# A recommender tower on one core: another layout for replicated field tiles, another first block, two waits moved

## The edit

- A tile of `x0_rep` held two neighbouring fields, 2t in partitions 0 to 63 and 2t+1 in 64 to 127. It now holds field t in partitions 0 to 31 and 96 to 127, and field 20+t in 32 to 95 (the last tile one field twice). So the tiles of one partition lie one after another in DRAM, and four tiles are one run of 8 KB. A group of four tiles is loaded by three DMAs (64, 32 and 32 partitions) where it was two of 64; the weights' rows are ordered to fit.
- The five shifted tiles of layer 0 are one DMA with runs of 10 KB, where it was five DMAs with runs of 2 KB; their pairs are dealt out anew.
- Columns of a chunk are ordered by half-dimension, sample, dimension in the half, where they were by dimension, sample. ScalarE's copies of turned blocks, VectorE's sum over the dimensions and the stores follow that order.
- The first block is turned by eight transposes of 20 rows in two PSUM buffers for each chunk, where it was two of 80 rows in one; ScalarE copies in two steps; the stores write runs of 1 KB, where it was 128 bytes. The turns of the third and fourth chunk are placed later.
- Ids of a block are loaded one block earlier, and the first three at the start. The wait for the stored result of a turn is moved from the turn's end to just ahead of the next result.

```diff
@@ -31,11 +31,14 @@
 
 SHIFTS_0, LAST_0, SHORT_0 = 5, 5, 6
 
+
 TILES, SHORT_K = 20, 19
 RING_X = 32
 
-AGAIN = 24
-X0_ROWS = 1 + FIELDS + AGAIN
+INNER = slice(32, 96)
+
+AGAIN = 20
+X0_ROWS = 1 + FIELDS + 29
 
 GROUPS = {
     0: [((LAST_0, SHORT_0), OWN), ((0, 1), SHARED), ((2, 3), WHOLE), ((4,), WHOLE)],
@@ -134,7 +136,7 @@
 FIRST = Section([(0, 0), (1, 0)] + steps_of([1]), plain=True)
 LOOP = Section(steps_of(range(2, 2 + STEPS)))
 
-FIRST_TURNS, FIRST_TURNS_AT = {0: 1, 3: 2, 6: 3}, {0: 1, 5: 2, 9: 3}
+FIRST_TURNS, FIRST_TURNS_AT = {0: 1, 3: 2, 8: 3}, {0: 1, 5: 2, 13: 3}
 LAST = Section(steps_of(range(2, STEPS)) + [(2, STEPS - 1)])
 assert len(LOOP.groups) % P_RING == 0 and LOOP.splits % HI_RING == 0
 
@@ -232,7 +234,8 @@
 
         h1 = sb("h1", [128, TOP1 // 128, TOP_ROWS])
         x0_sb = h1[0:2 * FIELDS].rearrange("p a b -> p (a b)")
-        first_x0_sb = h1[0:HALF_GATHERS * DIM].rearrange("p c (f g b) -> p c f g b", f=4, g=2)
+
+        first_x0_sb = [h1[32 * c:32 * c + 2 * FIRST_GATHERS].rearrange("p a b -> p (a b)") for c in range(PER_BLOCK)]
         h2 = sb("h2", [128, TOP2 // 128, TOP_ROWS])
         eye_sb = sb("eye_sb", [128, 128])
 
@@ -244,7 +247,7 @@
 
 
         own, own_last = x1, spare[:, 0, :]
-        turned, first_turned = spare, spare[0:HALF_GATHERS * DIM, 1, :]
+        turned, first_turned = spare, [spare[0:2 * FIRST_GATHERS, 1, :], x2[0:2 * FIRST_GATHERS, :]]
         top_a = spare[:].rearrange("p a (m n) -> p (a m) n", n=TOP_ROWS)
         top_b, top_c = top_a[:, 0:2, :], top_a[0:1, 2, :]
 
@@ -265,7 +268,7 @@
         gathered = [sem(f"gathered{r}") for r in range(2)]
         turned_ready, turned_taken, x0_stored = sem("turned_ready"), sem("turned_taken"), sem("x0_stored")
         own_loaded, own_last_loaded = sem("own_loaded"), sem("own_last_loaded")
-        shifts_loaded = [sem(f"shifts_loaded{r}") for r in range(3)]
+        shifts_loaded = sem("shifts_loaded")
         last_loaded = sem("last_loaded")
         own_ready, own_last_ready = sem("own_ready"), sem("own_last_ready")
         x0_loaded = [[sem(f"x0_loaded{r}_{k}") for k in range(5)] for r in range(2)]
@@ -293,6 +296,20 @@
 
             return 16 * FIELDS * n if r == 1 else FIRST_ROWS + 16 * FIELDS * (n - 1)
 
+        def fields_from(chunk, field, outer, inner, n=1):
+
+            base = x0_dram[bass.ds(chunk, 1), 1 + field:2 + field, :]
+            return bass.AP(base.tensor, base.offset, [[outer[0] * COLS, outer[1]],
+                                                      [inner[0] * COLS, inner[1]], [1, n * COLS]])
+
+        def tiles_to(tensor, rows, at, n):
+            return tensor[rows, at:at + n, :].rearrange("p t c -> p (t c)")
+
+        def used(section, j, rel, tiles):
+
+            groups = section.find(2, rel).groups
+            return Counts(section, j).groups + max(g.n for g in groups if set(g.tiles) & set(tiles)) + 1
+
         block = ctx.enter_context(nc.Block())
 
         @block.sync
@@ -304,7 +321,8 @@
                 sp.dma_start(first_ids[32 * f:32 * (f + 1), :, none:],
                              ids[0:ROWS, FIRST_GATHERS * f - 1 + none:FIRST_GATHERS * (f + 1) - 1]
                              .rearrange("(c b) i -> b c i", c=PER_BLOCK)).then_inc(first_ids_loaded, 16)
-            sp.dma_start(ids_sb[:, 1, :], ids[ROWS:2 * ROWS, :]).then_inc(ids_loaded[1], 16)
+            for b in (1, 2):
+                sp.dma_start(ids_sb[:, b % 2, :], ids[b * ROWS:(b + 1) * ROWS, :]).then_inc(ids_loaded[b % 2], 16)
             for dst, src in ((raw_direct, w0), (raw_mirror, w0_mirror), (w_plain[:, n_plain_0:, :], w12_plain),
                              (raw_own[:, n_own_0:, :], w12_own), (w_whole[:, n_whole_0:, :], w12_whole)):
                 sp.dma_start(dst, src).then_inc(weights_loaded, 16)
@@ -313,12 +331,6 @@
                 sp.wait_ge(gathered[r], before)
                 sp.sem_inc(waited, 1)
                 sp.dma_start(ids_sb[:, r, :], ids[bass.ds(b * ROWS, ROWS), :]).then_inc(ids_loaded[r], 16)
-
-            def fields_from(chunk, field, outer, inner):
-
-                base = x0_dram[bass.ds(chunk, 1), 1 + field:2 + field, :]
-                return bass.AP(base.tensor, base.offset, [[outer[0] * COLS, outer[1]],
-                                                          [inner[0] * COLS, inner[1]], [1, COLS]])
 
             def store_x0(b):
                 sp.wait_ge(turned_taken, TURNS * (b + 1))
@@ -333,19 +345,18 @@
             def store_first_x0(c):
 
                 if c < PER_BLOCK - 1:
-                    sp.wait_ge(first_turned_taken, c + 1)
+                    sp.wait_ge(first_turned_taken, TURNS * (c + 1))
                     signal = first_stored[c]
                 else:
                     sp.wait_ge(turned_taken, TURNS)
                     signal = x0_stored
                 sp.sem_inc(waited, 1)
-                halves = first_x0_sb.rearrange("p c f g b -> p c (f g) b")
+                fours = first_x0_sb[c].rearrange("p (f n) -> p f n", f=4)
                 base = x0_dram[c:c + 1, 0:1, :]
-                for row, p, half, n in ((0, 0, 0, 8), (FIELDS + HALF_GATHERS, 0, 1, 4), (FIELDS + 1, DIM, 0, 1)):
-                    rows = HALF_GATHERS * DIM - p
+                for row, p, four, n in ((0, 0, 0, 4), (FIELDS + 1, 2, 0, 1), (FIELDS + FIRST_GATHERS, 0, 1, 2)):
                     to = bass.AP(base.tensor, base.offset + row * COLS,
-                                 [[SAMPLES, rows], [HALF_GATHERS * COLS, n], [1, SAMPLES]])
-                    sp.dma_start(to, halves[p:, c, half:half + n, :]).then_inc(signal, 16)
+                                 [[COLS // 2, 2 * FIRST_GATHERS - p], [FIRST_GATHERS * COLS, n], [1, COLS // 2]])
+                    sp.dma_start(to, fours[p:, four:four + n, :]).then_inc(signal, 16)
 
             def load_layer0(section, j, rel):
 
@@ -369,9 +380,8 @@
                     sp.dma_start(shifts[32 * r:32 * (r + 1), SHORT_0, :],
                                  fields_from(c, 48, (1, 4), (1, 8))).then_inc(last_loaded, 16)
                 sp.dma_start(own_sb[:], fields_from(c, 0, (1, 32), (0, 4))).then_inc(own_loaded, 16)
-                for t in range(SHIFTS_0):
-                    sp.dma_start(shifts[:, t, :], fields_from(c, 4 * t, (1, 32), (1, 4))
-                                 ).then_inc(shifts_loaded[t // 2], 16)
+                sp.dma_start(tiles_to(shifts, slice(0, 128), 0, SHIFTS_0),
+                             fields_from(c, 0, (1, 32), (SHIFTS_0, 4), SHIFTS_0)).then_inc(shifts_loaded, 16)
 
             def load_x0(section, j, rel, k, before):
 
@@ -380,19 +390,15 @@
                     sp.sem_inc(waited, 1)
                 c = Counts(section, j).chunk + rel
                 at, loaded = x_slot(rel, 4 * k), x0_loaded[rel % 2][k]
-                sp.dma_start(x0_rep[0:KEPT, at:at + 4, :],
-                             fields_from(c, 8 * k, (0, KEPT), (2, 4))).then_inc(loaded, 16)
+
                 n = 3 if k == 4 else 4
-                sp.dma_start(x0_rep[KEPT:128, at:at + n, :],
-                             fields_from(c, 8 * k + 1, (0, KEPT), (2, n))).then_inc(loaded, 16)
+                for rows, field in ((INNER, TILES), (slice(0, INNER.start), 0), (slice(INNER.stop, 128), 0)):
+                    sp.dma_start(tiles_to(x0_rep, rows, at, n),
+                                 fields_from(c, field + 4 * k, (0, rows.stop - rows.start), (0, 1), n)
+                                 ).then_inc(loaded, 16)
                 if k == 4:
-                    sp.dma_start(x0_rep[KEPT:128, at + 3, :],
-                                 fields_from(c, FIELDS - 1, (0, KEPT), (0, 1))).then_inc(loaded, 16)
-
-            def used(section, j, rel, tiles):
-
-                groups = section.find(2, rel).groups
-                return Counts(section, j).groups + max(g.n for g in groups if set(g.tiles) & set(tiles)) + 1
+                    sp.dma_start(x0_rep[:, at + 3, :],
+                                 fields_from(c, SHORT_K, (0, 2), (0, KEPT))).then_inc(loaded, 16)
 
             for dst, src in ((eye_sb[:], eye), (bias_sb[:, 0:1], bias0), (bias_sb[:, 1:2], bias1),
                              (bias_sb[:, 2:3], bias2), (row0_sb[:], row0)):
@@ -416,10 +422,11 @@
             store_first_x0(3)
 
             def step_loads(section, j, rel):
-                if section is LOOP and rel % PER_BLOCK == 2:
-
-                    r = rel // PER_BLOCK % 2
-                    load_ids(2 * j + 2 + r, r, gathered_in(r, j + 1))
+                if section is LOOP and rel == 4:
+                    load_ids(2 * j + 3, 1, gathered_in(1, j + 1))
+                if section is LOOP and rel == 8:
+
+                    load_ids(2 * j + 4, 0, gathered_in(0, j + 2))
                 final = section is LAST and rel == STEPS - 1
                 if not final:
                     load_layer0(section, j, rel + 1)
@@ -559,8 +566,8 @@
                 at = rel % STEPS * SAMPLES
                 nc.vector.tensor_reduce(
```

(65 more changed lines are left out.)

## The computation

```python
def _L0_rec_ref(inputs, w0, w1, w2, b0, b1, b2):
    x0 = inputs                                   # [2048, 39, 16]
    xk = inputs
    direct = []
    for idx, (W, b) in enumerate([(w0, b0), (w1, b1), (w2, b2)]):
        z = jnp.einsum('bhd,bkd,hks->bsd', x0, xk, W) + b[None, :, None]   # s = 128
        z = jax.nn.relu(z)
        if idx != 2:
            half = z.shape[1] // 2
            xk = z[:, :half, :]
            direct.append(z[:, half:, :])
        else:
            direct.append(z)
    return jnp.sum(jnp.concatenate(direct, axis=1), axis=-1)

e = jnp.stack([tbl_0[ids[:, 0]], ..., tbl_38[ids[:, 38]]], axis=1)
z = _L0_rec_ref(e, ...)
h = jnp.concatenate([z, dense_ctx], axis=1)
h = jnp.maximum(h @ W_top1 + b_top1, 0.0)         # 272 -> 512
h = jnp.maximum(h @ W_top2 + b_top2, 0.0)         # 512 -> 256
y = h @ W_top3                                    # 256 -> 1
```

## Where the time went without the edit

| | before |
|---|---|
| median of 3 runs (lowest to highest) | 2550.03 us (2545.73 to 2551.78) |
| profiled execution, its own time | 2548.28 us |
| span in the profile | 2546.5 us |
| TensorE matmul busy (PE) | 2432.9 us, 96% |
| VectorE busy (DVE) | 2124.7 us, 83% |
| GpSimd busy (POOL) | 1932.9 us, 76% |
| ScalarE busy (ACT) | 1192.2 us, 47% |
| DMA packets, volume, mean rate | 295893, 507.69 MB, 199 GB/s |
| share of 16 DMA engines for the packets of the queue of SyncE | 82.0% |

### Profiler output for the unedited kernel

One profiled execution on the slowest core, in us unless ns is written; L12 is line 12 of the kernel. 1 busy time (PEld: TensorE's weight loads), 2 busy tenths in 40 slices (PEclk: granted clock), 3 DMA queues, 4 the chain that ended last, 5 costly groups with the idle time before them and its releaser, 6 DMA issues.

```text
span 2546.5 us, 31591 instructions
## 1 busy us (share of the span) xinstructions
PE 2432.9 (96%) x7748; PEld 1445.1 (57%) x7748; DVE 2124.7 (83%) x1994; ACT 1192.2 (47%) x1422; POOL 1932.9 (76%) x1208
## 2 busy tenths in 40 slices
PE   3899999999999999999999999999999999999998
PEld 1356555555555555555555556655566555566564
DVE  3689887898978988799887898888897888878993
ACT  1155454454444455445454554454544554444552
POOL 7588886887868878688877888878886887865652
PEclk9899999999999999999999999999999999999998
DMA  7889997988979989788887888969988789879980
GB/s 203 207 213 212 207 213 165 219 209 202 224 168 214 222 205 213 179 209 207 219 209 182 211 210 205 223 161 223 220 207 192 194 214 208 208 175 223 213 188 0
DMA packets 295893, 507.69 MB, mean 199 GB/s; under 512 B 39371, under 2 KB 57195, under 8 KB 295419
## 3 DMA queue, kind: packets, MB, share of 16 engines
q1 hardware_dynamic: 275659, 500.06, 82.0%
q0 software_dynamic: 20000, 5.16, 1.8%
q10 hardware_dynamic: 16, 0.01, 0.0%
HBM read 496.83 MB, written 8.27 MB: 198 GB/s over the span
## 4 chain that ended last, share of the span: by engine, by line
PE 40%; POOL 24%; issue 16%; DMA 7%; SPq 7%; DVE 4%; ACT 1%; POOLq 0%; DVEq 0%; ACTq 0%
PE acc L813 21%; POOL prod_lo L467 15%; POOL emb L450 9%; PE acc L837 6%; PE acc L823 5%; PE acc L821 5%; DVE prod L599 3%; DMA ids_sb<-ids 3%; DMA x_dram<-h 2%; DMA x_rep<-x_dram 2%; SPq L386 2%; SPq L383 1%; SPq L373 1%; SPq L369 1%; ACT prod_hi L697 1%
## 5 line engine op out<-in xcount | busy, mean ns | idle before, releaser
L467 POOL TENSOR_TENSOR prod_lo<-prod,prod_hi 128x1024 fp32r<-128x1024 f32 x562 | 1331.6, 2384 | 416.0 <-ACT prod_hi L697 409.6
L599 DVE TENSOR_TENSOR prod<-x,x_rep 128x1024 f32<-128x1024 f32 x1152 | 1336.8, 1216 | 171.6 <-PE acc L837 82.1
L813 PE MATMUL acc<-prod,w_whole 128*128 128x512 f32 x2944 | 1404.1, 597 | 1.4 <-DVE prod L599 0.9
L697 ACT CAST prod_hi<-prod 128x1024 fp32r<-128x1024 f32 x562 | 589.1, 1048 | 559.6 <-DVE prod L599 423.5
L813 PEld LDWEIGHTS acc<-prod,w_whole 128*128 128x128 f32 x2944 | 558.9, 191 | 426.3 <-issue 349.4
L837 PE MATMUL acc<-prod_lo,w_hi 128*128 128x512 f32 x1316 | 637.8, 554 | 40.5 <-POOL prod_lo L467 40.2
L450 POOL DMA_INDIRECT emb<-table,ids_sb x585 | 556.8, 952 | 137.9 <-issue 117.3
L821 PE MATMUL acc<-prod_hi,w_hi 128*128 128x512 f32 x1316 | 591.1, 449 | 30.0 <-ACT prod_hi L697 29.2
L823 PE MATMUL acc<-prod_hi,w_lo 128*128 128x512 f32 x1316 | 521.7, 396 | 0.0
L837 PEld LDWEIGHTS acc<-prod_lo,w_hi 128*128 128x128 f32 x1316 | 244.9, 189 | 298.5 <-issue 211.6
L821 PEld LDWEIGHTS acc<-prod_hi,w_hi 128*128 128x128 f32 x1316 | 248.0, 188 | 147.9 <-issue 58.2
(11 more groups left out here) (46 smaller groups left out, 647.3 us busy)
## 6 DMA issues: line engine op xcount, KB each, us to landing
x_rep<-x_dram SPq DMA_DIRECT2D x576, 512.0 KB, 12.1
shifts<-x_dram SPq DMA_DIRECT2D x384, 256.0 KB, 3.7
x_rep<-x_dram SPq DMA_DIRECT2D x64, 384.0 KB, 10.3
own_last_sb<-x_dram SPq DMA_DIRECT2D x64, 256.0 KB
shifts<-x_dram SPq DMA_DIRECT2D x256, 64.0 KB
own_sb<-x_dram SPq DMA_DIRECT2D x64, 256.0 KB, 4.0
emb<-table,ids_sb POOLq DMA_INDIRECT x585
x_rep<-x_dram SPq DMA_DIRECT2D x64, 128.0 KB, 11.4
```

Of the source, the lines that this page charges most:

```text
L467: nc.gpsimd.tensor_tensor(prod_lo[:, p:p + 2, :], prod[:, p:p + 2, :], prod_hi[:, hi:hi + 2, :].bitcast(f32), ALU.subtract).then_inc(pool_ ...
L599: nc.vector.tensor_tensor(to, x.unsqueeze(1).to_broadcast([128, n, COLS]), operand, ALU.mult).then_inc(prod_ready, 1)
L697: nc.scalar.copy(prod_hi[:, hi:hi + 2, :], src).then_inc(hi_ready, 1)
L813: last = nc.tensor.matmul(z, w_whole[:, k, :], prod[:, ring + i, :], start=first and i == 0, stop=final and i == len(g.tiles) - 1)
```

## On the chip

The edit cost 12.0% of the run time.

| | before | after |
|---|---|---|
| median (lowest to highest) | 2549.43 us (2545.73 to 2551.78) | 2853.22 us (2842.45 to 2869.52) |
| ratio, 95% interval | 1 | 1.1199 (1.1135 to 1.1262) |
| profiled execution, own time; span | 2548.28; 2546.5 us | 2869.52; 2867.7 us |
| TensorE idle in the span (span less busy) | 113.6 us | 340.2 us |

The account below looks back on a forecast made before the run. The prediction took TensorE to bound the loops. From 2550 us it took 14 us for moved waits and 9 us for the first block's stores, and added 2 us for extra turns and copies: 2529 us, range 2502 to 2553.

Parts of the forecast that it names:

- TensorE bounds the loops and no wait of TensorE names a transfer, so the form of the loads can give little: Loops: TensorE busy 309.40 of 315 us; longer runs give little beyond their share of some 6 us of waits a turn.
- VectorE's 56.5 us of waits for x0 tiles: Loops, 720 to 2295 us: VectorE's waits for loaded tiles, said to be mostly hidden from TensorE.
- the ring of products: Loops: the buffered products said to hide most of VectorE's 56.5 us of waits for x0 tiles.
- The way to the slower side: Loops: transfers a sixth slower per byte make DMA the bound, cost 33 us, end at 2575 us; slower had chance 0.13.
- Moved waits, 14 us: Turn ends in the loops: result store's wait moved and ids loaded earlier save seven turns of 2 us, 14 us.
- 1.7 us of ScalarE's stop at a turn's end: Turn's end: ScalarE stands after issuing the result store until the split; about 1.7 us could come back.
- the 0.8 us a turn of the ids: The other stop in a turn: ids loaded earlier spare some 0.8 us a turn, an estimate.
- First block, 9 us less 2 us: Ahead of the loops: stores in 1 KB pieces gain 9 us; additional turns and copies cost about 2 us.

Follow-up runs that it names:

- e1_short_16: The changed kernel with the last tile's load read as 128 times 1 instead of 2 times 64: 2498.35 us, 0.9811 of before.
- e4_short_4: The changed kernel with the last tile's load read as 4 times 32 instead of 2 times 64: 2668.09 us, in one run.

## Review

### Why the prediction was wrong

The forecast was 2529 us, within 2502 to 2553, a gain of 21 us from less waiting in the loops and ahead of them, with a chance of 0.13 for a slower kernel. Measured was 2853 us, 12% slower.

**The main cause** is one transfer per chunk. The last tile of a chunk holds one field in all 128 partitions, and the change loads it by one transfer whose source is the field's row taken 2 times 64. Written as 128 times 1, with the same bytes in the same 128 pieces and all else of the change kept, the kernel took 2498.35 us, 355 us less than the change and 1.9% less than before. Put alone into the kernel before, the 2-times-64 form took 2921.17 us, in one run, against 2546.14 us. In the changed kernel, taken 4 times 32, it cost about half, 2668.09 us, also in one run. In the records each form left its mark (runs e1_short_16, after and e4_short_4):

| the last tile's load | 128 times 1 | 2 times 64 | 4 times 32 |
|---|---|---|---|
| packets of 4 bytes, SyncE's queue | 23069 | 22173 | 22301 |
| fewer than with 128 times 1, for each of 64 chunks | 0 | 14 | 12 |
| landing records of this transfer at its end | 16 | 2 | 4 |
| packets of 2 KB in flight, mean of a stretch of it | 4.31, up to 13 | 2.06, up to 3 | 3.99, up to 6 |

The stretches are 1050 to 1054, 1074 to 1080 and 1084 to 1087 us. The small packets agree with one for each engine that takes part, 16, 2 and 4, and so do the landing records. No view names the engine of a packet, so the number of engines is concluded from these records and not seen directly. Why a source of 2 times 64 goes to two, no run shows; measured are the forms 2, 4 and 128 of one transfer.

**How one transfer of 256 KB becomes 12%.** By those records two engines carry 128 KB each where 16 would carry 16 KB, and the transfer is issued behind the chunk's other tiles. In the chain of the changed kernel (the line of work that ended last, 1000 to 1200 us) it lands 20 to 24 us after its issue. Written as 128 times 1 it lands after a median of 12.8 us, and the last transfer of a chunk's tiles before, half as large, after 11.4 us. VectorE needs it for the product of the last two tiles, the eighth of ten in layer 1, and waited 536.8 us over the span instead of 96.3. ScalarE's split of that product and TensorE's matmuls on it stand behind it. TensorE's idle time rose by 226.6 us (113.6 to 340.2), and its busy time by 94.6 us (2432.9 to 2527.5) for the same products, at a mean granted clock of 0.954 instead of 0.987. The two make up the 321.2 us between the spans. With the load written as 128 times 1 the same 7772 matmuls were busy 2413.1 us, at 0.992. The windows about one stop show the clock fall (the changed kernel; us, busy us and count of TensorE's matmuls, its weight loads, VectorE, ScalarE and GpSimd, then TensorE's granted clock, DMA share, GB/s):

```profile
1062.00:1083.00 21.00, 19.65 (x65) 11.80 (x63) 10.79 (x11) 5.04 (x6) 19.51 (x13) 1.00 1.03 210
1083.00:1088.80 5.80, 0.00 (x0) 0.00 (x0) 2.38 (x3) 1.01 (x2) 0.10 (x1) 0.60 0.67 133
1088.80:1091.00 2.20, 2.17 (x5) 1.79 (x6) 2.19 (x3) 0.59 (x1) 0.00 (x0) 0.50 0.13 56
1091.00:1096.00 5.00, 5.00 (x10) 2.32 (x10) 4.92 (x6) 2.65 (x3) 0.04 (x1) 0.66 0.31 82
1096.00:1101.00 5.00, 5.00 (x17) 3.02 (x16) 4.67 (x6) 3.04 (x4) 4.26 (x3) 1.00 0.19 58
```

TensorE stands for 7.17 us because of the late transfer, starts again at a granted clock of 0.50, and is back at 1.00 in the window from 1096 us. A matmul of 128x512 took 0.39 us ahead of the stop and 0.79 us right behind it.

**The steps of the prediction, one by one.**

- *TensorE bounds the loops and no wait of TensorE names a transfer, so the form of the loads can give little.* The rows were read rightly, but they say only what faster loads are worth, and not what a slower one costs. VectorE's 56.5 us of waits for x0 tiles, which the prediction set aside as mostly hidden by the ring of products, were the sign that one load had no slack: over the whole span these waits are 96.3 us, and all of them hang on the last transfer of a chunk's tiles. Once that load landed some 8 to 12 us later, 355 us, or 5.5 us a chunk, came through the ring to the end. This is the step that failed: the transfers were judged by bytes and length of runs, and the new access pattern of one of them was not read.
- *The way to the slower side: transfers a sixth slower per byte, DMA as the bound at a share over 1, 2575 us.* The side was the right one and the mechanism was not. (The 33 us of this rival make 2583 us on 2550, and 2576 with 7 off for the first block; a turn took 307.97 us by the stores of the results, not 315. The loads into 32 partitions are two of three, not half.) The DMA share fell from 0.87 to 0.69 in the stretch from 720 to 1035 us; the engines as a whole had time, one transfer had not. Of the loads into 32 partitions, which the prediction suspected, no loss shows: they are all in the kernel of 2498.35 us.
- *Moved waits, 14 us.* Moved alone in the kernel before, they gave 0.21% (0.07 to 0.36), about 5 us. The prediction put 1.7 us of ScalarE's stop at a turn's end down to the wait for the stored result. By ScalarE's records the store had landed at 1048.92 us, 3 us ahead of the split of the next product at 1051.99. The wait was 0.6 us of the stop (the loop's jump back stood 1.17 us after the store's issue, and 0.56 us with the wait moved). Most of the stop is the jump itself: the next step of ScalarE's sequencer began 2.5 to 2.8 us after it each time. It stays with the wait moved: the idle time ahead of the split fell from 2.70 to 1.81 us. Why the jump takes that long stays open. For the 0.8 us a turn of the ids the prediction gave no row, and 1.7 and 0.8 make 2.5 us a turn where its sum takes 2.
- *First block, 9 us less 2 us.* No gain shows. In the kernel with the load written as 128 times 1, SyncE's time to issue the stores ahead of the loops fell from 24.60 us (1.62 + 9.09 + 13.89) to 4.66 us (1.07 + 1.05 + 2.54), but the first of them started later, at 25.42 instead of 23.81 us. SyncE came to the third chunk's loads 4.4 us sooner (90.83 instead of 95.21 us), and to the fourth's at nearly the same time (121.26 and 121.75 us). The first result's store less one mean turn (of 307.97 us before and 301.15 us here) stands at 123.3 us before and 125.6 us here. The chain there no longer runs through the stores: from 40 to 190 us it lies on GpSimd (42.9% gathers, 20.7% low parts, the rest nearly all issue). The first block was not run by itself.
- *What the sum left out.* Without the slow load the change took 2498.35 us, below the range too. The new order of columns shortens VectorE's sum over the dimensions from 1998 to 1207 ns a chunk. Alone in the kernel before, that order of reading (with the old columns it adds up other elements, so only the time means something) gave 0.7% (0.41 to 1.0), 18 us, and the old order put back into the kernel of 2498.35 us cost 14 to 19 us. The diff shows this line, and it got no term.

Of the 48 us that the change gains once the load is written as 128 times 1, the sum gives 14 to 19 and the waits about 5. If the parts add up, which no run shows, some 25 us remain for the loads in runs of 8 and 10 KB, the order of the loads and the rest together. The time of the packets on SyncE's queue, as share times span, went from 2088 us (0.820 x 2546.5) to 1914 us (0.766 x 2498.6) per engine. From 720 to 2295 us, VectorE's wait for x0 tiles was 46.1 us, and 43.0 us with the sum's old order put back; with the old loads it was 56.5 us, and 64.0 and 70.9 us where the sum or the waits alone had made that kernel faster. This points to the loads. They were not run by themselves, and how the rest divides stays open.

### What to carry to other kernels

Read the access pattern of each transfer that a diff rewrites, not only its bytes and the length of its runs: an outer dimension of 2 held one load, by its small packets, its landing records and its packets in flight (2.06), to two of 16 DMA engines and cost 12%, and writing the same repetition as an outer dimension of 128 took it back. Where a mean DMA share falls while the kernel slows, look for the one transfer that everybody waits for, and count the small packets that end the transfers. A wait of an engine off the critical path marks the transfer that has no slack: VectorE's 96.3 us before all hung on the one load that the change then slowed. Before a stop is put down to a wait, see when what was waited for landed: here it had landed 3 us earlier, and the engine stood at its loop's jump.

### What was not expected of the hardware

- With fewer than half the packets for the same bytes (275659 to 125181 on SyncE's queue, its runs of 2 KB mostly replaced by runs of 6 to 10 KB) the time of these packets fell by 8% (2088 to 1914 us per engine, from the pages), not more.
- The loss went roughly with the bytes per engine: against the form that ends in 16 small packets, 355 us with 2 and 170 us with 4.
- The next step of ScalarE's sequencer began 2.5 to 2.8 us after its loop's jump back, at each of the six jumps, in the kernel before and with the waits moved.
- The order in which elements are taken showed in the times of VectorE and ScalarE. The sum over 16 dimensions with every 32nd element took 1998 ns, in runs of 8 elements 1207 ns; ScalarE's copy of half a turned block (78x512) took 584 ns with runs of 32 elements written and 1210 ns where it writes every eighth element (medians; the kernel before, and the one with the load written as 128 times 1). Why, no run here shows.
